# Row maxima copied first, a normalisation moved by one slot, and a new order of VectorE's mid-batch work in a fused attention and soft-mixture layer

### What is the reference?

```python
x = L0_attn_x                                   # (16, 256, 128)
y = layernorm(x)
kv_c = y @ W_kv                                 # 128 -> 32
kv_c = kv_c * rsqrt(mean(kv_c * kv_c) + 1e-6) * g_kv
q_c = y @ W_q                                   # 128 -> 64
k = concat(heads(kv_c @ W_kdec, 8), rotary(heads(y @ W_krope, 32)))
q = concat(heads(q_c @ W_qdec, 8), rotary(heads(q_c @ W_qrope, 32)))
v = heads(kv_c @ W_vdec, 8)
attn = softmax(causal(q @ k.T * 40 ** -0.5))
x = x + (attn @ v) @ W_o

z = layernorm(x)                                # 4096 tokens in all
logits = (z @ phi_w.T + phi_b)                  # 4096 x (64 experts x 32 slots)
D, C = softmax(logits, over slots), softmax(logits, over experts)
X = tanh(layernorm(clip(D.T @ z)))              # summed over tokens
Y = X @ expert_w + expert_b
x = x + C @ Y
```

### What was edited?

ScalarE: in slot 0 the copy of the previous batch's second half of maxima, with its DMA, comes first instead of after the exponential. The normalisation of the coming batch's input moves from the end of slot 7 to the next batch's slot 0, between the content copy and the exponential, and the first cast of the rotary key weights moves with it. VectorE: the low part of the query latents, the latent's sum of squares with its epsilon, and the second norm's shift move from the end of slot 3 to slot 4, behind the maximum of slot 4 and ahead of its rotation. At the start, the gain of the latents' norm is loaded ahead of the content weights, and the scaling of the content weights by it moves from the end of the first round of the loop to slot 5 of the second. The tiles that hold the raw and the scaled content weights move from `prod[0]` to `prod[1]`.

```diff
--- before.py
+++ after.py
@@ -125,7 +125,7 @@
 
 
         prod = [sb(f"prod{i}", [128, 2, 2, T]) for i in range(2)]
-        early = prod[0][:, :, :, :].rearrange("p a b t -> p (a b t)")
+        early = prod[1][:, :, :, :].rearrange("p a b t -> p (a b t)")
         craw = early[:, 0:384].rearrange("p (a c) -> p a c", a=3)
         cgain = early[:, 384:640].rearrange("p (a c) -> p a c", a=2)
 
@@ -564,12 +564,12 @@
             @block.scalar
             def _(act):
                 for i in range(4):
+                    act.dma_start(gain[32 * i:32 * i + 32, :], g_kv).then_inc(few_loaded, 16)
+                for i in range(4):
                     act.dma_start(craw[32 * i:32 * i + 32, 1:3, :], w_kcv).then_inc(few_loaded, 16)
                 act.wait_ge(first_loaded, 32)
                 act.activation(wlh[:, 0:QR], wqkv[:, 0:QR], ACT.Copy)
                 act.activation(wlh[:, QR:], wqkv[:, :], ACT.Copy).then_inc(latents_cast, 1)
-                for i in range(4):
-                    act.dma_start(gain[32 * i:32 * i + 32, :], g_kv).then_inc(few_loaded, 16)
 
                 def prepare():
                     act.wait_ge(wq_in, 32)
@@ -645,18 +645,24 @@
                     for s in range(8):
                         if s == 4 and has[0]:
                             maxima_out(k, par, 0)
+                        if s == 0 and has[-1]:
+                            maxima_out(k - 1, 1 - par, 1)
                         if s == 0 and has[1]:
                             wait(act, proj_done, 9 * (k + 1) + CONTENT + 1)
                             wait(act, content_lo, k + 1)
                             act.activation(cf[:, :], proj_of(9 * (k + 1) + CONTENT),
                                            ACT.Copy).then_inc(proj_read, 1)
+                        if s == 0 and has[2]:
+                            wait(act, xT_ps, k + 2)
+                            normalise(lambda i: xn[:, i, :], k + 2, rstd, nb, nb1_ready, xn_ready)
+                        if s == 0 and k == -2:
+                            act.wait_ge(wk_in, 16)
+                            act.activation(wkh, raw[:, 0:1024], ACT.Copy).then_inc(wk_cast, 1)
                         if s == 7 and has[-1]:
                             wait(act, pv_done, 4 * k)
                             wait(act, o_ps, k - 1)
                             act.activation(accs[:, :], acc[:, :], ACT.Copy).then_inc(accs_ready, 1)
                         exps(s)
-                        if s == 0 and has[-1]:
-                            maxima_out(k - 1, 1 - par, 1)
                         if s == 0 and has[1]:
                             wait(act, proj_read, 9 * (k + 1) + CONTENT + 1)
                             wait(act, content_out, 32 * (k + 1))
@@ -727,12 +733,6 @@
                             act.wait_ge(phi_ps, j + 1)
                             act.activation(high[:, 512 * j:512 * j + 512], proj[:, :],
                                            ACT.Copy).then_inc(high_ready, 1)
-                        if s == 7 and has[3]:
-                            wait(act, xT_ps, k + 3)
-                            normalise(lambda i: xn[:, i, :], k + 3, rstd, nb, nb1_ready, xn_ready)
-                        if s == 7 and k == -3:
-                            act.wait_ge(wk_in, 16)
-                            act.activation(wkh, raw[:, 0:1024], ACT.Copy).then_inc(wk_cast, 1)
                         u = tile_at(k, s)
                         if u is not None:
                             tile(u)
@@ -799,8 +799,10 @@
                     setup.link(ins)
                     setup.link(dve.tensor_copy(wkcv[:, :, :], cgain[:, :, :]))
                     for r in (32, 96):
-                        dve.tensor_tensor(wkcv[r:r + 32, :, :], cgain[r:r + 32, :, :],
-                                          wkcv[r:r + 32, :, :].bitcast(F32), ALU.subtract)
+                        ins = dve.tensor_tensor(wkcv[r:r + 32, :, :], cgain[r:r + 32, :, :],
+                                                wkcv[r:r + 32, :, :].bitcast(F32), ALU.subtract)
+                    ins.then_inc(weights_ready, 1)
+                    dve.wait_ge(weights_ready, 1)
 
                 def rotary_weights():
                     dve.wait_ge(wk_cast, 1)
@@ -814,12 +816,10 @@
                     dve.wait_ge(loaded, 16 * LOADS)
                     dve.wait_ge(cast, 7)
                     for c in range(2):
-                        ins = dve.tensor_tensor(content_order(wqcl)[:, :, :, :, c],
-                                                content_raw[:, :, :, :, c],
-                                                content_order(wqch)[:, :, :, :, c].bitcast(F32),
-                                                ALU.subtract)
-                    ins.then_inc(weights_ready, 1)
-                    dve.wait_ge(weights_ready, 1)
+                        dve.tensor_tensor(content_order(wqcl)[:, :, :, :, c],
+                                          content_raw[:, :, :, :, c],
+                                          content_order(wqch)[:, :, :, :, c].bitcast(F32),
+                                          ALU.subtract)
 
                 dve.memset(pairs(ks[0]), MINUS_ONES).then_inc(filled, 1)
                 dve.memset(pairs(qs[0]), 0.0).then_inc(filled, 1)
@@ -939,6 +939,21 @@
                     for s in range(8):
                         if s != 0 and has[0]:
                             maxima(s)
+
+
+                        if s == 4 and has[2]:
+                            wait(dve, qh_ready, k + 3)
+                            wait(dve, ssum_ready, k + 3)
+                            dve.tensor_tensor(lq[par][64:128, :], pre[64:128, T:2 * T],
+                                              lq[par][64:128, :].bitcast(F32),
+                                              ALU.subtract).then_inc(ql_ready, 1)
+                            dve.tensor_scalar(skv[:, :], ssum[:, :], float(KVR * RMS_EPS), None,
+                                              ALU.add).then_inc(skv_ready, 1)
+                        if s == 5 and k == -2:
+                            queries_content()
+                            keys_content()
+                        if s == 4 and has[-2]:
+                            shift_of(nb2, moments2, rstd2, rstd2_ready, k - 1, nb2_ready)
                         if s == 0 and has[-2]:
                             wait(dve, o_ps, k - 1)
                             heads = post[:, :].rearrange("p (h a) -> p h a", a=16)
@@ -969,18 +984,6 @@
                                               ALU.add).then_inc(x2_ready, 1)
                             wait(dve, x2_ready, k - 1)
                             stats_of(k - 2, stats2, c_ln2)
-                        if s == 3 and has[2]:
-                            wait(dve, qh_ready, k + 3)
-                            wait(dve, ssum_ready, k + 3)
-                            dve.tensor_tensor(lq[par][64:128, :], pre[64:128, T:2 * T],
-                                              lq[par][64:128, :].bitcast(F32),
-                                              ALU.subtract).then_inc(ql_ready, 1)
-                            dve.tensor_scalar(skv[:, :], ssum[:, :], float(KVR * RMS_EPS), None,
-                                              ALU.add).then_inc(skv_ready, 1)
-                        if s == 3 and k == -2:
-                            queries_content()
-                        if s == slot(k, 3) and has[-2]:
-                            shift_of(nb2, moments2, rstd2, rstd2_ready, k - 1, nb2_ready)
                         if s == 5 and has[3]:
                             if k + 3 < 2:
                                 dve.wait_ge(x_first, 16)
@@ -1015,7 +1018,6 @@
                                           ALU.subtract)
                         dve.tensor_tensor(wll[:, QR:], wqkv[:, :], wlh[:, QR:].bitcast(F32),
                                           ALU.subtract).then_inc(latents_ready, 1)
-                        keys_content()
                 steps(step)
                 for u in range(len(WITH), TILE_STEPS):
                     tile(u)
```

### Where does the old version spend its time?

The page is one execution under the profiler, slowest core; times in us unless marked ns, Lnnn a source line. Parts: engine busy times, 40 slices in busy tenths (PEclk is TensorE's granted clock), DMA queues, the critical chain, the costliest instruction groups (busy, mean ns, idle before and its releaser), DMA issues. The chain is left out here.

```text
span 937.9 us, 17383 instructions
## 1 busy us (share of the span) xinstructions
PE 843.3 (90%) x6404; PEld 614.1 (65%) x6404; DVE 761.3 (81%) x1068; ACT 442.5 (47%) x891; POOL 416.0 (44%) x409
## 2 busy tenths in 40 slices
PE   2687888888898888887999999999999999999987
PEld 2576777777777777655566666666666766667653
DVE  5566777877888878655999999999967889988884
ACT  3335656656666656645333333343354534444420
POOL 3657777767777777723554554445520000000000
PEclk9779999999999999999999999999999999999999
DMA  6345544444454454430072000000000000000000
GB/s 164 98 138 174 140 138 141 143 139 140 135 143 139 139 141 141 138 107 2 1 190 39 1 1 0 1 1 1 1 1 1 1 12 12 12 3 9 12 11 23
DMA packets 50990, 66.46 MB, mean 71 GB/s; under 512 B 6745, under 2 KB 39865, under 8 KB 50777
## 3 DMA queue, kind: packets, MB, share of 16 engines
q1 hardware_dynamic: 50010, 65.08, 24.8%
q10 hardware_dynamic: 896, 0.26, 0.2%
HBM read 42.12 MB, written 23.07 MB: 69 GB/s over the span
## 5 line engine op out<-in xcount | busy, mean ns | idle before, releaser
L477 POOL TENSOR_TENSOR e<-e,rden_d 128x1024 f32<-128x1024 f32 x64 | 122.6, 1916 | 119.3 <-DVE rden_d L834 119.3
L616 ACT ACTIVATE pt<-score 128x768 f32<-128x768 f32 x128 | 103.4, 808 | 114.6 <-PE score L1163 104.4
L899 DVE TENSOR_REDUCE mx<-score 128x6 f16<-128x768 f32 x128 | 122.8, 959 | 24.1 <-PE score L1179 23.3
L916 DVE TENSOR_TENSOR prod<-sums,rope 128x512 f32<-128x512 f32 x128 | 87.9, 687 | 52.1 <-PE sums L1148 50.1
L1108 PE MATMUL sums<-e,xn 128*128 128x512 f32 x256 | 121.1, 595 | 1.1 <-DVE raw L870 0.8
L599 ACT ACTIVATE e<-score 128x1024 f32<-128x1024 f32 x64 | 65.5, 1023 | 98.5 <-PE score L1093 98.5
L494 POOL TENSOR_SCALAR_AFFINE_SELECT pt<-pt 128x512 f32<-128x512 f32 x128 | 81.3, 636 | 59.0 <-ACT pt L616 59.0
L1175 PE MATMUL score<-mask,identb 128*128 128x256 bf16 x256 | 72.5, 283 | 26.2 <-DVE mx L899 22.6
L511 POOL TENSOR_TENSOR rl<-rot,rh 128x512 f16<-128x512 f32 x64 | 74.3, 1161 | 45.4 <-DMA rope_d<-rl 38.1
L1163 PE MATMUL score<-qs,ks 128*128 128x128 f16 x768 | 64.5, 220 | 26.4 <-DMA qs<-mT 25.1
L503 POOL TENSOR_TENSOR rot<-prod 128x512 f32<-128x512 f32 x64 | 81.6, 1275 | 1.7 <-DVE prod L916 1.7
(11 more groups left out here) (228 smaller groups left out, 2044.5 us busy)
## 6 DMA issues: line engine op xcount, KB each, us to landing
ks<-rope_d SPq DMA_DIRECT2D x96, 128.0 KB
qs<-rope_d SPq DMA_DIRECT2D x96, 128.0 KB
rope_d<-rh SPq DMA_DIRECT2D x64, 128.0 KB
rope_d<-rl SPq DMA_DIRECT2D x64, 128.0 KB
ks<-content_d SPq DMA_DIRECT2D x96, 32.0 KB
qs<-content_d SPq DMA_DIRECT2D x96, 32.0 KB
content_d<-ch SPq DMA_DIRECT2D x16, 128.0 KB, 4.3
content_d<-cl SPq DMA_DIRECT2D x16, 128.0 KB, 6.0
```

Source lines behind the costliest of these rows:

```text
L477: pool.tensor_tensor(w, w, rden_d[:, u % 2, :].unsqueeze(2) .broadcast_to([128, HALF_E, SLOTS]), ALU.mult).then_inc(scaled, 1)
L616: act.activation(pt[:, (u // 2) % 2, at:at + 2, :], score[:, 0:2, 0:384], ACT.Exp, scale=SCALE).then_inc(exp_done, 1)
L899: dve.tensor_reduce(mx[:, half, :, at:at + 3:2].rearrange("p b e -> p e b"), score[:, 2:4, 0:384].rearrange("p e (b t) -> p e b t", b=3), ...
L916: dve.tensor_tensor(prod[side][:, c % 2], proj_of(9 * b + m).rearrange("p (a t) -> p a t", a=2), rope[:, :, :], ALU.mult).then_inc(proj_re ...
```

### What were the times without the change?

| what | before |
|---|---|
| time, median of 3 runs | 943.28 us (941.94 to 945.15) |
| the profiled execution | 939.64 us, span 937.9 us |
| TensorE / VectorE / ScalarE / GpSimd busy over the span | 90% / 81% / 47% / 44% |
| the same from 200 to 300 us (attention) | 88.07 / 80.77 / 61.83 / 72.65 us |
| granted TensorE clock, 0 to 50 us, 200 to 300 us | 0.85, 1.00 |
| ScalarE in slot 0 before the maxima's copy: normalisation `xn` (L641), content copy `cf` (L651), exponential `pt` (L616) | 0.88, 0.57, 0.79 us |

### Faster or slower?

Run time stayed within half a per cent, down by 0.45%.

| | before | after |
|---|---|---|
| median, 8 runs each | 943.48 us | 939.16 us (933.77 to 943.18) |
| ratio, 95% interval | | 0.9955 (0.9935 to 0.9975) |
| the profiled execution, its span | 939.64, 937.9 us | 938.69, 937.0 us |
| TensorE / VectorE / ScalarE / GpSimd busy, 100 to 430 us | 285.16 / 253.03 / 199.95 / 229.16 | 291.05 / 236.99 / 199.05 / 227.45 |

The change gains 4.3 us, 0.45%, where 21.6 us were forecast. The ratios of the experiments further down are to launches of the kernel before that ran beside them, whose medians were 942.88 us for the first four, 940.97 us for the two with fewer loads and 942.26 us for the last two. One launch of the kernel with the new start alone took 2080 us and one of the kernel with short loads 1061 us: their medians, 940.08 and 931.49 us, count that launch (939.89 and 931.34 us without it), and their ratios do not.

A forecast was written before the change was run, and what follows sets the result against it. No engine full, a loop through two maxima loads bounds each batch: 1.2 plus 0.2 us, 1.4 us over some 14 batches, gives 19.6 us; with 2.0 us at the start, 943.3 less 21.6 gives 921.7 us. Predicted 922, range 912 to 936 us.

The forecast's parts named there:

- No engine is full; a batch goes round a loop through two loads of maxima.: Attention: the batch's loop through two row-maxima loads sets the pace; TensorE lost 19.6 us there, 1.6 us a batch.
- The second half's load, 1.2 us a batch: ScalarE's earlier maxima copy lets the second half's products start sooner: 1.3 us gained, 1.2 us expected on average.
- The middle, 0.2 us a batch: VectorE's mid-batch order removes TensorE's 1.16 us wait for a maximum; almost none reaches the end, 0.2 us counted.
- The start, 2.0 us: Loading the gain first ends ScalarE's 6.31 us idle for the latents; scaling returns later, 2.0 us net.
- The 4.35 us charged for the scaling: At the start, scaling the content weights comes back in front of the second rotation and costs 4.35 us.
- The other side: Slower case: longer maxima load, late exponential, content copy and normalisation hold TensorE 0.3 us a batch; about 948 us, chance 0.04.

The follow-up runs named there:

- the first four: Kernel before with ScalarE's order alone (941.69 us) or VectorE's alone (945.08 us); changed kernel with 12 useless matmuls (937.10 us) or products behind the projection (936.01 us).
- the last two: Kernel before with only the new start (940.08 us); changed kernel with 8 of 24 loads a batch cut to one head (931.49 us).

### Why was the prediction wrong?

The forecast was 922 us (912 to 936), 21.6 us faster. Measured were 939.16 us, 4.3 us faster, ratio 0.9955 (0.9935 to 0.9975). The direction held, the size did not.

**The main cause.** During attention SyncE's DMA queue takes as long for a batch as the engines do, 24.0 us, and the change does nothing for the queue. The queue sends the rotary and content pieces to DRAM, waits for them to land and fetches them back in 24 loads a batch. In the kernel before it waited 73.9 us for its own transfers from 100 to 380 us and 2.5 us for an engine (78.8 and 3.8 us in the changed kernel), and its 34 issues lasted 16.0 us of each batch; with the waits and the gaps between issues that is the whole batch. So 15 batches took 361.96 us before and 362.20 us after. With 8 of the 24 loads left out in both kernels, the kernel before took 936.25 us and the changed one 907.74 us: the change is then worth 28.5 us. It does shorten the engines' round, by 1.6 us a batch with the queue relieved where 1.4 us were forecast, and the full queue keeps all of it.

**"No engine is full; a batch goes round a loop through two loads of maxima."** This step failed. The loop was read rightly, but it was taken for the only one, and the queue of the rotary and content loads was put at nothing. Two rounds of nearly the same length ran side by side: with 8 loads a batch left out of the kernel before, its queue waited 86.1 us for engines instead of 2.5 us, 15 batches of its trace took 356.46 us instead of 361.96 us, and the kernel became just 4.7 us faster. With the loads left out and the change in place, the 15 batches took 332.72 us. The range stopped at 936 us because the sum had no term for a second limit.

**The second half's load, 1.2 us a batch.** The copy of the maxima did move ahead and TensorE's wait there went (1.50 us before 222.64 us, none before 217.84 us). The 19.6 us that the forecast read as this wait, 1.6 us a batch, were the waits for both halves' loads: the second half's share was 11.9 us, 1.0 us a batch, and 1.3 us were left of it after the change. The 16.8 us that this was to bring over 14 batches did not come. With ScalarE's new order alone the kernel took 941.69 us, ratio 1.0004 (0.9977 to 1.0032). There TensorE's wait for the first half's load grew from 7.7 to 13.5 us and its wait for the content copy from 0.2 to 5.4 us. GpSimd and ScalarE waited longer for rotary buffers whose stores had not left: 25.3 us for 19.1 and 12.7 us for 6.6.

**The middle, 0.2 us a batch.** The reading that the wait for slot 4's maximum is given back in front of the first half's load was right: that wait went from 0.50 to 1.95 us in the batches shown. With VectorE's new order alone it grew from 7.7 to 21.3 us over 280 us, and the kernel took 945.08 us, ratio 1.0022 (1.0005 to 1.0039). Even the 0.2 us were too much.

**The start, 2.0 us.** This term held in its size, in part by luck. Run alone, the new start took 940.08 us, ratio 0.9973 (0.9953 to 0.9993), 2.5 us by these 0.27%. The 4.35 us charged for the scaling in its new place were too high, it took 2.0 us: its first four instructions stand with 3.13 us in the trace of before and with 0.77 us in that of the changed kernel; why they were longer before was not measured. The shift `nb` came 4.1 us sooner in the changed kernel, but the first copy of maxima only 2.5 us, and where the difference went was not followed.

**The other side.** The sentence on a slower end (maxima loads that take longer beside the rotary loads, a late content copy that holds TensorE) named things that appeared. TensorE waited 4.8 us for the content copy from 100 to 380 us, where it had waited 0.2 us. Where it waited for the first half's load, its products began 6.3 us after the start of ScalarE's copy on average (12 waits), where it had been 6.1 us (11 waits). But they are no limit of their own: with the 8 loads left out of the changed kernel, its matmuls did not wait for the content copy at all, and 1.4 us were left of the 26.2 us that it had waited for the maxima's loads. And the time did not rise to 948 us.

**What did not count.** TensorE's clock fell to half in four short stretches at or close behind long waits for the first half's load (2.1 to 2.7 us), so that the granted clock from 100 to 430 us was 0.98 after the change. With 12 matmuls without use in front of that load the clock was 1.00 and TensorE was busy 13.6 us longer, and the kernel took 937.10 us, ratio 0.9942 (0.9920 to 0.9964), which the runs do not tell from the change's own. Nor was that wait the limit: with the waiting products moved behind the projection the kernel took 936.01 us, ratio 0.9931 (0.9906 to 0.9956), 3 us less where 16 us had been expected.

**What is left open.** With the 8 loads kept in number but cut to one head, the changed kernel took 931.49 us. So of the 31.4 us that leaving them out gave, 7.7 us belong to their bytes, and 23.7 us came only when they were not issued. How much of these is the time of the issues themselves, and how much the small transfers that were still in flight, was not separated. Whether the queue's 24 us would fall as well if some of its loads were issued by another engine was not tried. How much of the 4.3 us beyond the start's 2.5 us is real can't be told within these intervals.

### What carries over to other kernels?

Before a gain in the engines' round is multiplied by the number of batches, ask the DMA queue's own waits: a queue that waits only for its own transfers to land, and hardly ever for an engine (73.9 against 2.5 us here), has no slack, and it is a second round of the same length. Add up its issues, gaps and waits over one batch. Read a wait by the place where it stands before pricing it: 19.6 us for "the maxima's load" were two waits of 11.9 and 7.7 us. And where a wait is removed, look which others grow: here the first half's load and the content copy took back what the second half's load had given.

### What did the runs show of the hardware?

One issue is short beside its transfer, but the issues of one queue follow each other and add up. The loads of 128 KB as the kernel before issued them, from 100 to 380 us (in ns: shortest, median, longest):

```profile
L404 SPq DMA_DIRECT2D ks<-rope_d x69: 302/421/2020, 106.1 to 371.7; - x69
L404 SPq DMA_DIRECT2D qs<-rope_d x69: 302/357/1483, 108.2 to 375.9; - x69
```

Such an issue held the queue for 0.3 us at the least and now and then for 1.5 to 2.0 us, 0.50 us on average, and all issues of a batch held it for 16.0 of 24.0 us. The Trainium skill, "DMA: Bandwidth & Descriptors", section "Issuing engines are not separate DMA queues", says that issuing from several engines saves only the sequencer's time, "which is usually small relative to the DMA itself". For a single transfer the trace agrees: the content stores took 0.53 and 0.74 us to issue and 4.2 to 6.4 us from issue to landing. But the 34 issues of a batch stand one behind the other, and together they were two thirds of the batch.

The issues that stayed became a little shorter when 8 loads a batch were left out of the kernel before: the stores of the rotary low parts went from 0.72 to 0.53 us, the rotary loads of the keys from 0.59 to 0.47 us. Issuing fell from 16.0 to 11.6 us a batch.
